# Loading images by rows of 1 KB and reordering the first loads in a one-core transformer layer

## The chip, the core and the metric

The kernel runs on one core of one Trainium2 chip. The core has five engines that run their own instruction lists and meet through semaphores: TensorE (PE, matrix products, with its weight loads shown as PEld), VectorE (DVE), ScalarE (ACT), GpSimd (POOL) and SyncE (SP), which here only issues transfers. Sixteen DMA engines move the data. The metric is the device time of one execution in microseconds (us), and the median of several runs stands for a kernel.

## The reference

Eight images of 128 x 512 are cut into patches of 8 x 8. Each patch becomes a token of 64 numbers, a bias and a position embedding are added, and one transformer layer follows: attention and a feed-forward part with eight experts, of which each token takes two.

```python
patches = xs.reshape(B, mp, PATCH, fp, PATCH).transpose(0, 1, 3, 2, 4).reshape(B, mp * fp, PATCH * PATCH)
h = jnp.einsum('bnk,ek->bne', patches, W) + b + pos_embed
h = h + attention(layernorm(h), Wq, bq, Wk, bk, Wv, bv)
scores = layernorm(h) @ Wg + bg
_, idx = jax.lax.top_k(scores, 2)
h = h + sum_over_the_two_experts(gelu(layernorm(h) @ W1[e] + b1[e]) @ W2[e] + b2[e])
```

## The kernel before

The order is written out by hand, engine by engine, with semaphores between them. Work on tokens is cut into 8 groups of 128 patches for the embedding and the attention, and into 16 groups for the feed-forward part. The change touches only the start, before the first group.

The start goes like this. **Images.** `x` (2 MB) is loaded into `x_sb`, whose 128 partitions are (frame half `fh`, image, row block). `load_x` (L232) is called by SP for `fh` 0 and by ACT for `fh` 1, and each call issues four transfers: `part` 0 and 1 (the left and the right 16 patches of the half) times `q` 0 and 1 (images 0 to 3 and 4 to 7). A row of such a transfer is 128 floats, 512 B. **Regroup.** VectorE copies each of the eight pieces from `x_sb` to `x_pt` (`regroup_x`, L243), which puts the 8 x 8 numbers of a patch side by side. Each copy waits for its own transfer and counts up `x_ready[part]`. **Weights of the projections.** `tok_w`, `wq`, `wk`, `wv` go into `w_rows` by four transfers that POOL issues ahead of its memsets (L305). **TensorE.** It first runs 20 filler transposes of the identity (`keep_clock`, L819) once `ident` is there, waits for all four weights, transposes them (L825, `wt_ps`), runs 8 more fillers, and waits for `x_ready[0]` to reach 4. Then it transposes the patches in eight steps of four (L837); from step 4 on it needs `x_ready[1]`, and step 7 also needs the weights to be copied out of the bank that it overwrites (L545, L546). VectorE copies the even steps to `pt` (L551) and ACT the odd ones (L404). When all eight copies are done, TensorE makes the tokens of group 0 (`embed`, L850) and everything else follows from there. **Other loads.** SP's list goes on after its part of `x` with the token bias (`tokb_sb`), the position embedding (`posb`, rows of 256 B), the biases of the projections, and then the fourteen transfers of the feed-forward weights and constants (`ld_ffn`, L267 to L282). POOL adds `tokb_sb` to `posb` (L322), which VectorE needs for the first token group (L559). ACT reads the feed-forward weights for the first time at L463, in the sixth pass of the attention's loop.

Of the kernel before, what the change touches and what calls it, by code (L numbers as in the profile page):

```python
# [36 lines left out]
P = 128  # L37
R = 8
C = 1024
E = 64  # L40
NH = 8
# [28 lines left out]
def bass_vit_layer_kernel(nc, x, tok_w, tok_b, pos, wq, bq, wk, bk, wv, bv, wg, bg, w1, b1, w2, b2,  # L70
# [3 lines left out]
    with ExitStack() as ctx:  # L74
        def sb(name, shape, dt=F32):
            return ctx.enter_context(nc.sbuf_tensor(name, shape, dt))

        def sem(name):
            return ctx.enter_context(nc.semaphore(name))
# [3 lines left out]
        w_rows = sb("w_rows", [E, 4, 2, E])  # L83
        w_bd = sb("w_bd", [P, 4, P])
        tokb_sb = sb("tokb_sb", [P, E])
# [27 lines left out]
        x_sb = sb("x_sb", [P, 2, PATCH, 32, PATCH])  # L113
        x_pt = sb("x_pt", [P, 32, 2, PATCH, PATCH])
        pt = sb("pt", [P, 4, NH, P])
        posb = sb("posb", [P, NH, E])
# [54 lines left out]


        ld_ident, ld_w, ld_bias = sem("ld_ident"), sem("ld_w"), sem("ld_bias")
        ld_x = [[sem(f"ld_x{part}_{n}") for n in range(4)] for part in range(2)]
        x_ready = [sem("x_ready_left"), sem("x_ready_right")]
        ld_ffn, ld_qkb, ld_bv = sem("ld_ffn"), sem("ld_qkb"), sem("ld_bv")
        res_out, res_in = sem("res_out"), sem("res_in")
# [54 lines left out]
        def load_x(eng, fh):  # L232


            images = x.rearrange("(q b) o (m p) c -> q (b o m) p c", q=2, p=PATCH)
            for part in range(2):
                for q in range(2):
                    at = fh * 256 + part * 128
                    eng.dma_start(x_sb[fh * 64:(fh + 1) * 64, q, :, part * 16:(part + 1) * 16, :]
                                  .rearrange("m p f w -> m p (f w)"),  # L240
                                  images[q, :, :, at:at + 128]).then_inc(ld_x[part][2 * fh + q], 16)

        def regroup_x(eng, copy, part, fh, q):  # L243

            at, f = slice(fh * 64, (fh + 1) * 64), slice(part * 16, (part + 1) * 16)
            eng.wait_ge(ld_x[part][2 * fh + q], 16)
            copy(x_pt[at, f, q].rearrange("m f p w -> m p f w"), x_sb[at, q, :, f]).then_inc(x_ready[part], 1)

        def patches_out(t):

# [4 lines left out]
        @block.sync  # L255
        def _(sp):
            sp.dma_start(ident[:], c_ident).then_inc(ld_ident, 16)
            load_x(sp, 0)
            sp.dma_start(tokb_sb[:], tok_b.partition_broadcast(P)).then_inc(ld_bias, 16)
            sp.dma_start(posb[:], pos[0].rearrange("(g c) e -> c g e", g=NH)).then_inc(ld_bias, 16)  # L260
            sp.wait_ge(zeroed, 2)
            for n, b in enumerate((bq, bk)):
                for row in range(2):
                    sp.dma_start(bias_raw[row:row + 1, n, :], b.rearrange("(a e) -> a e", a=1)).then_inc(ld_qkb, 16)
            sp.dma_start(bias_coef[:], c_bias).then_inc(ld_qkb, 16)
            sp.dma_start(bv_sb[:].rearrange("c h d -> c (h d)"), bv.partition_broadcast(P)).then_inc(ld_bv, 16)
            w1_in = w1.rearrange("x d h -> d x h")  # L267
            for half in range(2):
                sp.dma_start(w1_raw[half * E:(half + 1) * E], w1_in).then_inc(ld_ffn, 16)
            sp.dma_start(aug_raw[0:E].rearrange("d (x h) -> d x h", x=NX), w1_in).then_inc(ld_ffn, 16)  # L270
            sp.dma_start(aug_raw[E:E + 16], c_rows).then_inc(ld_ffn, 16)
            for n in range(2):
                sp.dma_start(aug_raw[E + 16 + n:E + 17 + n],
                             b1.rearrange("(a x) h -> a (x h)", a=1)).then_inc(ld_ffn, 16)
            for n in range(2):
                sp.dma_start(b2_raw[E + 8:E + 16, n * E:(n + 1) * E], b2).then_inc(ld_ffn, 16)
            sp.dma_start(coef[:], c_coef).then_inc(ld_ffn, 16)
            sp.dma_start(w2_sb[:], w2.rearrange("x h d -> h x d")).then_inc(ld_ffn, 16)
            for half in range(2):
                sp.dma_start(wg_raw[half * E:(half + 1) * E], wg).then_inc(ld_ffn, 16)  # L280
            sp.dma_start(bg_sb[:], bg.partition_broadcast(P)).then_inc(ld_ffn, 16)
            sp.dma_start(prio[:], c_prio).then_inc(ld_ffn, 16)  # L282

            res_rows = h_dram.rearrange("(g c) f -> g c f", g=NH)
            with sp.Fori(0, NH) as g:
                sp.wait_ge(h_ready, g + 1)
                sp.dma_start(res_rows[g], h_sb[:, g, :]).then_inc(res_out, 16)

            sp.wait_ge(res_out, 16 * NH)
            sp.dma_start(h2[:].rearrange("a j r e -> a (j r e)"),  # L290
                         h_dram.rearrange("(a j) f -> a (j f)", j=8)).then_inc(res_in, 16)

            out_v = out.rearrange("r (a j) e -> j a r e", j=8)
            with sp.Fori(0, NG // 2) as j:
                for half in range(2):
                    sp.wait_ge(out_ready, 2 * j + half + 1)
                    sp.dma_start(out_v[j, :, GT * half:GT * (half + 1), :],
                                 o_sb[:, 2 * j + half, :].rearrange("a (r e) -> a r e", r=GT)).then_inc(stored[half], 16)
            for half in range(2):
                sp.wait_ge(stored[half], 16 * (NG // 2))  # L300
# [1 line left out]

        @block.gpsimd
        def _(pool):
            for n, w in enumerate((tok_w, wq, wk, wv)):  # L305
                pool.dma_start(w_rows[:, n], w.unsqueeze(1).to_broadcast([E, 2, E])).then_inc(ld_w, 16)
            nc.gpsimd.memset(bias_raw[:], 0.0).then_inc(zeroed, 1)
            nc.gpsimd.memset(b2_raw[:], 0.0).then_inc(zeroed, 1)
            nc.gpsimd.memset(w_bd[:], 0.0).then_inc(zeroed, 1)
# [8 lines left out]
            nc.gpsimd.memset(bias_sel[0:2, :].bitcast(F32), 1.0).then_inc(zeroed, 1)  # L318
            pool.wait_ge(zeroed, 10)

            pool.wait_ge(ld_bias, 16 * 2)
            nc.gpsimd.tensor_tensor(posb[:], posb[:], tokb_sb[:].unsqueeze(1).to_broadcast([P, NH, E]),  # L322
                                    ALU.add).then_inc(posb_ready, 1)
            def centre1(g):
# [71 lines left out]

        @block.scalar
        def _(act):
            load_x(act, 1)

            for t in range(1, 8, 2):
                act.wait_ge(pt_ps, t + 1)
# [131 lines left out]
        @block.vector  # L534
        def _(dve):
            chain = Chain(dve, dve_chain)
            for part in range(2):
                for q in range(2):
                    for fh in (1, 0):
                        regroup_x(dve, nc.vector.tensor_copy, part, fh, q)  # L540

            dve.wait_ge(zeroed, 4)
            dve.wait_ge(wt_ps, 1)
# [270 lines left out]
        def _(pe):  # L814
            def keep_clock(n, bank):


                for _ in range(n):
                    nc.tensor.transpose(ps[:, bank, 384:512], ident[:], ident[:])  # L819
# [9 lines left out]
            for t in range(8):  # L829
                if t == 0:  # L830
                    keep_clock(8, 0)
                if t % 4 == 0:
                    pe.wait_ge(x_ready[t // 4], 4)
                if t == 7:
                    pe.wait_ge(wbd_ready, 2)
                for f in range(4):
                    mm = nc.tensor.transpose(ps[:, t, f * P:(f + 1) * P],  # L837
                                             x_pt[:, 4 * t + f].rearrange("m q p w -> m (q p w)"), ident[:])
                mm.then_inc(pt_ps, 1)
# [261 lines left out]
```

## Time and profile before

| | us |
|---|---|
| median of 3 runs | 271.51 (271.25 to 271.8) |
| span of the profiled execution | 270.0 |
| PE busy in the span | 247.7 (92%) |
| DVE busy | 180.6 (67%) |
| ACT busy | 143.9 (53%) |
| POOL busy | 82.2 (30%) |

The profile gives the span between the first and the last instruction of one execution. What lies around it is the difference to the device time, 271.51 - 270.0 = 1.5 us. A matmul's busy time holds its whole passage through the pipelined array, so a busy PE is not one at its peak. "PEclk" is the clock that was granted to TensorE, 1.00 for 2.4 GHz and 0.50 for 1.2 GHz. The time from the issue of a transfer to its landing ends when its semaphore is complete.

### The profile page before, as it was taken

What the parts mean: (1) busy time and instruction counts of PE and PEld (TensorE: products, weight loads), DVE (VectorE), ACT (ScalarE), POOL (GpSimd) and SP (SyncE); (2) the same over time, 40 slices, a digit from 0 to 9 for tenths busy, and PEclk for the clock granted to TensorE, in tenths of its full rate; (3) what the DMA queues carried; (4) which work ended last, traced back from release to release, by engine and by line L of the source; (5) the groups of instructions that cost most, each with busy time, mean ns of one, the idle gap of its engine ahead of it and who ended that gap; (6) DMA issues with size and microseconds to landing.
All of it is one profiled execution on the core that took longest, in us unless ns stands there. A gap on an engine that the chain in (4) does not pass through costs nothing.

```text
span 270.0 us, 4983 instructions
## 1 busy us (share of the span) xinstructions
PE 247.7 (92%) x1544; PEld 159.5 (59%) x1544; DVE 180.6 (67%) x539; ACT 143.9 (53%) x263; POOL 82.2 (30%) x98
## 2 busy tenths in 40 slices
PE   6388689999999867999999999999999999999993
PEld 5277679999998867544544455445445444444440
DVE  1587279999997577766866776776776686665222
ACT  1061144557855723567457557656656647646540
POOL 8112536567762540332033033033023123110000
PEclk9779799999999997999999999999999999999999
DMA  7991011100153000000000000000000000000101
GB/s 140 234 180 46 37 39 40 41 13 32 39 184 167 2 0 4 1 0 19 2 19 19 0 19 19 0 19 19 15 5 19 19 0 19 19 1 19 23 0 39
DMA packets 18959, 10.25 MB, mean 38 GB/s; under 512 B 11950, under 2 KB 17710, under 8 KB 18816
## 3 DMA queue, kind: packets, MB, share of 16 engines
q1 hardware_dynamic: 16704, 8.88, 13.4%
q10 hardware_dynamic: 2112, 1.05, 2.0%
q8 instruction: 9, 0.15, 0.3%
q0 software_dynamic: 128, 0.13, 0.2%
q14 instruction: 6, 0.05, 0.1%
HBM read 5.86 MB, written 4.19 MB: 37 GB/s over the span
## 4 chain that ended last, share of the span: by engine, by line
PE 65%; DVE 15%; POOL 6%; ACT 5%; issue 4%; DMA 3%; DVEq 0%; POOLq 0%
PE ps L999 24%; PE ps L991 13%; PE ps L992 11%; PE ps L1011 4%; DMA w_rows<-in_L_attn_Wv_dram 3%; PE ps L976 3%; PE ps L819 2%; POOL xc L328 2%; PE ps L969 2%; DVE s L581 2%; DVE kdiag L617 2%; ACT x_sb L412 2%; DVE qmax L593 2%; DVE s L566 2%; DVE h_sb L559 1%
## 5 line engine op out<-in xcount | busy, mean ns | idle before, releaser
L503 ACT ACTIVATE hid<-ps 128x1024 f32<-128x1024 f32 x64 | 65.5, 1023 | 48.7 <-PE ps L992 47.3
L999 PE MATMUL ps<-hid,w_sb 128*64 128x512 f32 x256 | 69.0, 618 | 0.1
L991 PE MATMUL ps<-xhl,w_hh 128*128 128x512 f32 x128 | 56.4, 440 | 1.3 <-ACT xm L493 1.3
L992 PE MATMUL ps<-xm,w_aug 82*128 82x512 f32 x128 | 50.5, 395 | 0.0
L363 POOL TENSOR_TENSOR rstd<-var,minus_half 128x4 f32<-128x4 f32 x16 | 16.1, 1007 | 108.7 <-DVE var L719 103.5
L991 PEld LDWEIGHTS ps<-xhl,w_hh 128*128 128x128 f32 x128 | 24.3, 190 | 19.0 <-ACT hid L503 13.0
L999 PEld LDWEIGHTS ps<-hid,w_sb 128*64 128x64 f32 x256 | 12.6, 134 | 23.7 <-issue 22.7
L870 PE MATMUL ps<-w_bd,x_pt 128*128 128x128 f32 x192 | 26.7, 285 | 0.0
L870 PEld LDWEIGHTS ps<-w_bd,x_pt 128*128 128x128 f32 x192 | 26.0, 201 | 0.7
L992 PEld LDWEIGHTS ps<-xm,w_aug 82*128 82x128 f32 x128 | 24.4, 191 | 2.8
L493 ACT ACTIVATE xm<-ps 18x128 fp32r<-18x128 f32 x64 | 17.1, 267 | 14.2 <-PE ps L982 13.6
L726 DVE TENSOR_TENSOR xhl<-ps,xhl 64x256 fp32r<-64x256 f32 x32 | 13.5, 423 | 12.0 <-ACT xhl L488 11.4
L819 PE MATMUL ps<-ident 128*128 128x128 f32 x124 | 19.0, 323 | 2.7 <-DMA ident<-const_ident_dram 2.7
L819 PEld LDWEIGHTS ps<-ident 128*128 128x128 f32 x124 | 17.8, 170 | 2.8 <-DMA ident<-const_ident_dram 2.7
L757 DVE COPY ys<-ps 128x512 f32<-128x512 f32 x16 | 11.1, 692 | 12.3 <-PE ps L999 12.3
L344 POOL TENSOR_TENSOR rstd<-var,minus_half 128x8 f32<-128x8 f32 x8 | 13.2, 1653 | 14.3 <-DVE var L585 14.3
L976 PEld LDWEIGHTS ps<-wg_hl,xhl 128*128 128x128 f32 x64 | 8.4, 190 | 12.9 <-DVE xhl L726 12.8
L763 DVE TENSOR_TENSOR osum<-ps,h 128x256 f32<-128x256 f32 x16 | 6.8, 425 | 12.4 <-PE ps L1011 12.4
L1011 PEld LDWEIGHTS ps<-ident,ys 128*128 128x128 f32 x64 | 6.7, 140 | 13.8 <-issue 12.2
L488 ACT ACTIVATE xhl<-ps 64x256 fp32r<-64x256 f32 x32 | 12.0, 374 | 2.8 <-PE ps L969 2.4
L718 DVE TENSOR_REDUCE s2b<-sq 128x4 f32<-128x256 f32 x16 | 6.7, 420 | 10.1 <-ACT sq L483 10.1
L376 POOL CAST xm<-xhl 64x512 fp32r<-64x512 f32 x16 | 9.6, 602 | 8.7 <-PE ps L992 8.7
(112 smaller groups left out, 396.5 us busy)
## 6 DMA issues: line engine op xcount, KB each, us to landing
residual_by_patch<-h_sb SPq DMA_DIRECT2D x8, 256.0 KB, 2.0
h<-residual_by_patch SPq DMA_DIRECT2D x1, 2048.0 KB, 8.0
out_dram<-xc SPq DMA_DIRECT2D x16, 128.0 KB, 2.0
x_sb<-in_x_dram ACTq DMA_DIRECT2D x4, 256.0 KB, 7.7
x_sb<-in_x_dram SPq DMA_DIRECT2D x4, 256.0 KB, 8.9
w_raw<-in_L_ffn_W_dram SPq DMA_DIRECT2D x2, 256.0 KB
posb<-in_L_tok_pos_embed_dram SPq DMA_DIRECT2D x1, 256.0 KB, 10.4
aug_raw<-in_L_ffn_W_dram SPq DMA_DIRECT2D x1, 256.0 KB
```

What stands on the lines that cost most here:

```text
L344: nc.gpsimd.tensor_tensor(rstd[:, g, :], var[:, g, :], minus_half[:], ALU.pow).then_inc(rstd_ready, 1)
L363: nc.gpsimd.tensor_tensor(rstd2[:, p], var2[:, p], minus_half[:, 0:GT], ALU.pow)\
L493: ins = nc.scalar.activation(xm[p][E:KM, t * P:(t + 1) * P], ps[32 * t:32 * t + NM, B_GATE, 0:P], ACT.Copy)
L503: nc.scalar.activation(hid[:, pair % 2], ps[:, at:at + 2, :], ACT.Gelu).then_inc(hid_ready, 1)
L726: nc.vector.tensor_tensor(tiles(xhl[p][E:P], odd), tiles_ps(odd), tiles(xhl[p][0:E], odd).bitcast(F32), ALU.subtract).then_inc(xhl_ready, 1)
L819: nc.tensor.transpose(ps[:, bank, 384:512], ident[:], ident[:])
L870: mm = nc.tensor.matmul(ps[:, bank, b * P:(b + 1) * P], xnt[:, g, b, :], w_bd[:, n, :], start=not bias, stop=(not bias or b == 3), skip_gr ...
L976: mm = nc.tensor.matmul(ps[:, B_GATE, t * 2 * NX:(t + 1) * 2 * NX], xhl[p][:, t * P:(t + 1) * P], wg_hl[:], start=True, stop=True)
L991: nc.tensor.matmul(ps[:, bank, :], w1_hh[:, e, :], xhl[p][:], start=True, stop=False)
L992: mm = nc.tensor.matmul(ps[:, bank, :], w_aug[:, e * HID:(e + 1) * HID], xm[p][:], start=False, stop=True)
L999: mm = nc.tensor.matmul(ps[k * E:(k + 1) * E, B_DOWN, :], w2_sb[:, 2 * pair + k, :], hid[:, pair % 2, k, :], start=False, stop=(pair == 3) ...
L1011: mm = nc.tensor.transpose(ps[:, B_YT, t * P:(t + 1) * P], ys[:, p, t * P:(t + 1) * P], ident[:])
```

## The change

The images come in four transfers and not in eight: each takes the 256 frames of a half, so that a row is 1 KB, and the left and the right part land together. The four weight transfers move from POOL's list to the head of ACT's, ahead of ACT's part of `x`. The token bias moves from SP's list to the end of ACT's first loads, with a semaphore of its own. The feed-forward weights are held back: SP waits for all of `x` before it issues them. The regroup takes four copies over all 128 partitions, each waiting for two transfers; VectorE makes the two of the left part and ACT the two of the right part.

```diff
-            for part in range(2):
-                for q in range(2):
-                    at = fh * 256 + part * 128
-                    eng.dma_start(x_sb[fh * 64:(fh + 1) * 64, q, :, part * 16:(part + 1) * 16, :]
-                                  .rearrange("m p f w -> m p (f w)"),
-                                  images[q, :, :, at:at + 128]).then_inc(ld_x[part][2 * fh + q], 16)
+            for q in range(2):
+                eng.dma_start(x_sb[fh * 64:(fh + 1) * 64, q].rearrange("m p f w -> m p (f w)"),
+                              images[q, :, :, fh * 256:(fh + 1) * 256]).then_inc(ld_x[2 * fh + q], 16)
-        def regroup_x(eng, copy, part, fh, q):
-            at, f = slice(fh * 64, (fh + 1) * 64), slice(part * 16, (part + 1) * 16)
-            eng.wait_ge(ld_x[part][2 * fh + q], 16)
-            copy(x_pt[at, f, q].rearrange("m f p w -> m p f w"), x_sb[at, q, :, f]).then_inc(x_ready[part], 1)
+        def regroup_x(eng, copy, part, q):
+            f = slice(part * 16, (part + 1) * 16)
+            for fh in range(2):
+                eng.wait_ge(ld_x[2 * fh + q], 16)
+            copy(x_pt[:, f, q].rearrange("m f p w -> m p f w"), x_sb[:, q, :, f]).then_inc(x_ready[part], 1)
...
         def _(sp):
             sp.dma_start(ident[:], c_ident).then_inc(ld_ident, 16)
             load_x(sp, 0)
-            sp.dma_start(tokb_sb[:], tok_b.partition_broadcast(P)).then_inc(ld_bias, 16)
-            sp.dma_start(posb[:], pos[0].rearrange("(g c) e -> c g e", g=NH)).then_inc(ld_bias, 16)
+            sp.dma_start(posb[:], pos[0].rearrange("(g c) e -> c g e", g=NH)).then_inc(ld_pos, 16)
...
+            for n in range(4):
+                sp.wait_ge(ld_x[n], 16)
             w1_in = w1.rearrange("x d h -> d x h")
...
         def _(pool):
-            for n, w in enumerate((tok_w, wq, wk, wv)):
-                pool.dma_start(w_rows[:, n], w.unsqueeze(1).to_broadcast([E, 2, E])).then_inc(ld_w, 16)
...
-            pool.wait_ge(ld_bias, 16 * 2)
+            pool.wait_ge(ld_bias, 16)
+            pool.wait_ge(ld_pos, 16)
...
         def _(act):
+            for n, w in enumerate((tok_w, wq, wk, wv)):
+                act.dma_start(w_rows[:, n], w.unsqueeze(1).to_broadcast([E, 2, E])).then_inc(ld_w, 16)
             load_x(act, 1)
+            act.dma_start(tokb_sb[:], tok_b.partition_broadcast(P)).then_inc(ld_bias, 16)
+
+            for q in range(2):
+                regroup_x(act, nc.scalar.copy, 1, q)
...
             chain = Chain(dve, dve_chain)
-            for part in range(2):
-                for q in range(2):
-                    for fh in (1, 0):
-                        regroup_x(dve, nc.vector.tensor_copy, part, fh, q)
+            for q in range(2):
+                regroup_x(dve, nc.vector.tensor_copy, 0, q)
...
                 if t % 4 == 0:
-                    pe.wait_ge(x_ready[t // 4], 4)
+                    pe.wait_ge(x_ready[t // 4], 2)
```

The head of ACT's list, with the semaphores that each instruction waits for. Before:

```order
L397 UNCONDITIONAL_BRANCH [waits barrier_Pool_Activation_PE_DVE_SP_release]
L239 DMA x_sb<-in_x_dram 64x8x128 x4
L404 ACT_TABLE_LOAD
L404 ACTIVATE pt<-ps 128x4x2x64 [waits pt_ps] x4
L407 ACTIVATE bias_round<-bias_raw 128x128 [waits ld_qkb]
L408 ACTIVATE bias_part<-bias_raw,bias_coef 128x128
```

Now (`ld_x0` and `ld_x1` are SP's halves of the images 0 to 3 and 4 to 7, `ld_x2` and `ld_x3` ACT's):

```order
L399 DMA w_rows<-in_L_tok_W_dram 64x2x64
L399 DMA w_rows<-in_L_attn_Wq_dram 64x2x64
L399 DMA w_rows<-in_L_attn_Wk_dram 64x2x64
L399 DMA w_rows<-in_L_attn_Wv_dram 64x2x64
L238 DMA x_sb<-in_x_dram 64x8x256 x2
L401 DMA tokb_sb<-in_L_tok_b_dram 128x64
L246 ACT_TABLE_LOAD [waits ld_x2]
L246 COPY x_pt<-x_sb 128x8x16x8 [waits ld_x0]
L246 COPY x_pt<-x_sb 128x8x16x8 [waits ld_x3,ld_x1]
L409 ACTIVATE pt<-ps 128x4x2x64 [waits pt_ps] x4
```

ACT has seven transfers to issue and not four, two copies come ahead of its first copy of patches, and its table load now stands behind a wait for a transfer. On SP, before:

```order
L239 DMA x_sb<-in_x_dram 64x8x128 x4
L259 DMA tokb_sb<-in_L_tok_b_dram 128x64
L260 DMA posb<-in_L_tok_pos_embed_dram 128x8x64
L264 DMA bias_raw<-in_L_attn_bq_dram 1x64 [waits zeroed]
L264 DMA bias_raw<-in_L_attn_bq_dram 1x64
L264 DMA bias_raw<-in_L_attn_bk_dram 1x64 x2
L265 DMA bias_coef<-const_bias_dram 128x2
L266 DMA bv_sb<-in_L_attn_bv_dram 128x64
L269 DMA w_raw<-in_L_ffn_W_dram 64x8x128 x2
```

Now:

```order
L238 DMA x_sb<-in_x_dram 64x8x256 x2
L258 DMA posb<-in_L_tok_pos_embed_dram 128x8x64
L262 DMA bias_raw<-in_L_attn_bq_dram 1x64 [waits zeroed]
L262 DMA bias_raw<-in_L_attn_bq_dram 1x64
L262 DMA bias_raw<-in_L_attn_bk_dram 1x64 x2
L263 DMA bias_coef<-const_bias_dram 128x2
L264 DMA bv_sb<-in_L_attn_bv_dram 128x64
L269 DMA w_raw<-in_L_ffn_W_dram 64x8x128 x2 [waits ld_x2,ld_x3,ld_x1,ld_x0]
```

SP comes to the position embedding two transfers of `x` and the token bias earlier, and the first feed-forward transfer now waits for all of `x`.

## Rows read from the trace of the kernel before

**Rows 1.** The chain that ended last, 0 to 24 us: start, us, what
```profile
3.20 8.25 DMA w_rows<-in_L_attn_Wv_dram
11.50 0.69 PE ps L825 x4
12.19 1.90 PE ps L819 x8
14.08 3.12 PE ps L837 x16
17.22 2.80 ACT pt L404 x3
20.07 1.17 PE ps L850 x8
```

**Rows 2.** Timeline, 0 to 24 us: start, us, engine, line, operation, what it waited for
```profile
2.67 4.24 PE L819 MATMUL ps<-ident 128*128 128x128 f32 x20 [2.67 <-DMA ident<-const_ident_dram]
1.21 2.65 SPq L239 DMA_DIRECT2D x_sb<-in_x_dram  x4
9.94 0.69 DVE L247 COPY x_pt<-x_sb 64x1024 f32<-64x1024 f32 x1 [1.35 <-DMA x_sb<-in_x_dram]
11.72 1.43 SPq L269 DMA_DIRECT2D w_raw<-in_L_ffn_W_dram  x2
13.88 5.06 PE L837 MATMUL ps<-ident,x_pt 128*128 128x128 f32 x32
14.05 0.69 DVE L247 COPY x_pt<-x_sb 64x1024 f32<-64x1024 f32 x1 [0.34 <-DMA x_sb<-in_x_dram]
15.56 4.00 DVE L551 COPY pt<-ps 128x512 f32<-128x512 f32 x4
15.65 1.28 POOL L322 TENSOR_TENSOR posb<-posb,tokb_sb 128x512 f32<-128x512 f32 x1 [7.93 <-DMA posb<-in_L_tok_pos_embed_dram]
21.33 0.69 DVE L559 TENSOR_TENSOR h_sb<-ps,posb 128x512 f32<-128x512 f32 x1 [1.77 <-PE ps L850]
23.07 3.44 PE L819 MATMUL ps<-ident 128*128 128x128 f32 x30
```

**Rows 3.** Stretches (us): PE busy, granted clock, DMA share, GB/s moved
```profile
core 0: us, PE busy (x), PEclk, DMA share, GB/s
4.00:7.00 3.00, 2.91 (x15) 1.00 1.17 192
9.00:12.00 3.00, 0.50 (x4) 0.65 1.22 272
23.00:24.00 1.00, 1.00 (x12) 1.00 0.77 262
79.50:83.50 4.00, 3.64 (x51) 1.00 0.97 414
```

**Rows 4.** More stretches in the same columns, cut where the granted clock changes
```profile
6.91:9.90 2.99, 0.00 (x0) 1.00 1.22 237
9.90:11.50 1.60, 0.00 (x1) 0.50 1.21 267
11.50:16.70 5.20, 5.20 (x26) 0.50 1.26 197
30.38:33.79 3.41, 3.41 (x16) 0.50 0.00 0
102.06:105.47 3.41, 3.41 (x18) 0.50 0.02 5
```

**Rows 5.** Timeline of ACT, 60 to 66 us
```profile
63.63 1.04 ACT L463 ACTIVATE w_hh<-w_raw 128x1024 fp32r<-128x1024 f32 x1
```

**Rows 6.** Lines of 0 to 23 us: busy, mean ns, idle before
```profile
L404 ACT ACT_TABLE_LOAD x1 | 1.3, 1283 | 3.5 <-issue 3.5
```

**Rows 7.** The chain that ended last, 88 to 110 us
```profile
101.83 4.50 PE ps L819 x26
```

More of the change, by code:

```diff
@@ L173, in bass_vit_layer_kernel @@
         ld_ident, ld_w, ld_bias = sem("ld_ident"), sem("ld_w"), sem("ld_bias")
-        ld_x = [[sem(f"ld_x{part}_{n}") for n in range(4)] for part in range(2)]
+        ld_x = [sem(f"ld_x{n}") for n in range(4)]
+        ld_pos = sem("ld_pos")
         x_ready = [sem("x_ready_left"), sem("x_ready_right")]
```

## The prediction

> **What bounds the kernel now.** I read the chain of waits first, because the change touches only the first 20 us, and what counts there is which wait ends last. In [rows 1] the chain starts with the last projection weight, issued by POOL at 3.20 and landed at 11.45. Then come TensorE's four weight transposes, 8 fillers, the patch transposes, ACT's last copies of patches, and at 20.07 the first embedding. From there on every engine works for the next token groups and none of the changed loads is waited for, so the gain or loss of the change is how far 20.07 moves, plus what the moved clock makes of the rest. The timeline [rows 2] shows what the chain hides. The left part of the images is regrouped at 9.94 + 0.69 = 10.63, so TensorE could have begun patches then; it began at 13.88 because of the weights. The last right-hand copy ends at 14.05 + 0.69 = 14.74, and TensorE needs that only at 17.2. So the weights bound the start, and the images come second. Third I read the clock. In [rows 4] TensorE stands still from 6.91, the granted clock falls to 0.50 (1.2 GHz) at 9.90, and it is back at 1.00 only at 16.70, 5.2 us after work began again. The first half of the patch transposes runs at the low clock.
>
> **Weights ahead of x.** The four weight transfers leave POOL and open ACT's list. ACT issues its first transfer at about the time SP does, and SP's four 64-partition transfers take 2.65 us, 0.66 each [rows 2]. Four weight issues of at most that are over by 0.8 + 2.6 = 3.4. In the trace the identity, a transfer of half that size, is there at 2.67, 1.9 after its issue. I put the last weight at about 5.5, and say 8.5 at the latest. TensorE's first filler ends at 6.91 [rows 2], and the weight transposes and 8 fillers take 0.69 + 1.90 = 2.6 at the low clock [rows 1]. They are done by 9.5, and by 11.1 in the late case. The weights leave the chain. What is late next is the image, which now has to wait behind 0.13 MB of weights, and the left part no longer comes early: both parts land together. POOL loses 2.6 us of issuing and has its memsets done sooner, which nobody waits for.
>
> **The images.** The time T at which all of x has landed is the main term. To be moved are 2.10 MB of x, 0.13 of weights and 0.07 of identity, 2.29 MB, from about 2.0 on. No row shows loads with 1 KB rows. From below: before, 512 B rows ran at 192 GB/s while POOL's transfers and memsets were under way and at 272 when they were nearly over [rows 3], over 2 to 12 us 222 on average. From above: stores with 2 KB rows moved 262 GB/s at a DMA share of 0.77, so 340 at a full share, and the reload with 16 KB rows moved 414 [rows 3]. The data then takes 2.29/0.222 = 10.3 us or 2.29/0.340 = 6.7. I take 290, just above the 272 of 512 B rows undisturbed, since POOL's transfers are gone and rows are longer: 7.9. To this comes a tail: before, most of 2.3 MB had been moved by 12 yet the last piece landed at 14.05 at the latest, because the position embedding is queued behind x and the DMA engines do not run level. I allow 1.0. T = 2.0 + 7.9 + 1.0 = 10.9, with 9.7 and 13.3 as ends.
>
> The Trainium skill ("DMA: Bandwidth & Descriptors", Specifications) gives 512 B as the smallest transfer that reaches line rate. By this rule 1 KB rows gain nothing over 512 B. In [rows 3] rows of 512 B stay at 272 where long rows reach 414, so the trace speaks for some gain, though loads and stores differ. By the rule T would be 2.0 + 2.29/0.272 + 1.0 = 11.4, half a microsecond later than by my rate.
>
> **The regroup in four copies.** A VectorE copy of 64 x 1024 takes 0.69 [rows 2]. Time goes with the elements of a partition, so 128 x 1024 should take 0.69 too: the left part is ready at T + 0.75, as the copy for images 0 to 3 is done earlier. ACT has the right part. Its nearest row is a 128 x 1024 activation of 1.04 [rows 5]. Its table load of 1.28 [rows 6] now stands behind the wait for ACT's first half of x, which should land 2 us or more ahead of T. Then the right part is ready at T + 1.1; if that half lands with the rest, at T + 1.3 + 1.1 + 1.1 = T + 3.5. TensorE needs it after 16 transposes, T + 0.75 + 3.3 at the low clock (16 x 0.21) and T + 2.6 at the high one. So it costs nothing in the first case and at most 0.9 in the second. VectorE is freed for the weights' copies before the patch copies start.
>
> **Feed-forward weights held back.** SP issued the first at 11.72 anyway [rows 2], when x was nearly through. With T = 10.9 they go out about then. Queued behind the wait on SP are those fourteen transfers and then the residual stores. ACT reads the weights at 63.6 [rows 5], 40 us later, which covers it. I cost it at nothing. Position embedding and token bias land about T + 1, POOL's add takes 1.28 [rows 2], and the first use was 1.3 us after the embedding's start. Nothing.
>
> **The patch transposes.** TensorE starts them at s = T + 0.75 = 11.65, about 2 us after its fillers ended or more. At the low clock a 128-column transpose takes 4.24/20 = 0.21, at the high one 3.44/30 = 0.115 [rows 2]. The clock will have been lost in the pause or be lost soon, as it was before, and the question is when it returns. After 5.2 us, as in [rows 4]: 25 at the low clock, 7 at the high one, 6.0 us. After 2.2 us: 2.2 + 21.5 x 0.115 = 4.7. Before it was 5.06. I take 5.4. From the end of the transposes to the embedding lie 20.07 - 18.94 = 1.13, ACT's last copy. New start of the embedding: 11.65 + 5.4 + 1.13 = 18.2. Gain 1.9.
>
> **The rest of the chain.** Two later stretches run at the low clock, 30.38 to 33.79 and 102.06 to 105.47 [rows 4]. In the second, 26 fillers take 4.50 on the chain [rows 7] against 26 x 0.115 = 3.0. The whole of it is at its worst now; a shift of the work against the falls of the clock can only keep it or cut it, by up to 1.5, and the first stretch can move by as much either way. I take 0.3 off. Sum: 270.0 - 1.9 - 0.3 = 267.8 of span, and with the 1.5 around it, which is how the profiled run stands to the median of 271.51, **269.3 us**.
>
> **The rivals.** *A larger gain.* The images arrive by 9.7 and the clock holds or is back early: s = 10.45. ACT's and VectorE's copies then set the pace: 8 transposes 0.9, 0.3 to ACT's start, 2.8 + 1.07 for four copies [rows 1], embedding at 15.5. Gain 4.5 at the very end; with one of the two alone 3, time 267.0 to 268.4. For it speaks the rate of long rows, against it that the clock fell after every long pause. *No change.* T = 12.8: the rate of the whole start, 222 GB/s, is set by the memory and not by the packets. s = 13.55, embedding at 20.1 with 5.4 of transposes, time 271.2 with the 0.3. For it: only the mean of the trace. The Trainium skill's rule would be a milder form of it, and gives 269.8. *Slower.* TensorE falls to the low clock in a pause that is now longer, since its fillers end at 9 and no longer run up to the patches. With the return 5.2 us after the restart the embedding starts at s + 6.0 + 1.13, past the old 20.07 once s passes 12.94, that is T past 12.2. At T = 13.3 it is 21.2, 1.1 later, 272.6. Before, the late weights had one good side: the array was already busy for 2.4 us when the patches began. *The change does not do what it says.* Weights behind SP's images could still land late. To matter they must land after 8.9, with s at 11.65; then the gain shrinks by what they are late. I put this within the first forecast's spread.
>
> **How the numbers follow.** Forecast (gain 1 to 3.2) 0.57; larger gain 0.14; no change (gain up to 1.0, the smaller half under 0.5) 0.18; slower 0.11. The range reaches from 267.5, inside the larger gain, to 271.7, past no change. About 0.2% (0.54 us) is what a measurement of this kernel tells from no change. Of the no-change case 0.05 lies over that. Faster 0.76, same 0.14, slower 0.10.
>
> **What would show it.** Weight transposes right at 6.9, ahead of a pause of TensorE that ends with VectorE's copy. Four x landings, the last near 10.9, and a rate near 290 GB/s from 3 to 10 us. The clock's fall and return around the patches, 32 transposes in 4.7 to 6.0 us, and the embedding near 18.2. ACT's table load between the landings. Feed-forward issues at T. What would make it wrong: a rate below 230, a tail of x longer than 1 us, or a clock that stays low through all 32 transposes.

## The result and the profile after

The changed kernel takes 276.22 us (median of 4 runs, 276.04 to 277.75) against 271.45 (271.25 to 271.8). The ratio is 1.0185, 95% interval 1.0147 to 1.0224: slower by 4.8 us, where 269.3 was forecast. The profiled execution has a span of 274.5 and took 276.31.

The chain that ended last in the changed kernel, 0 to 45 us (start, us, what), answers to [rows 1]:

```profile
4.14 13.53 DMA x_sb<-in_x_dram
17.75 0.70 DVE x_pt L246
18.50 6.58 PE ps L840 x32
25.11 1.03 ACT pt L409
26.18 1.17 PE ps L853 x8
...
40.01 2.72 issue
42.77 1.05 POOL xc L327
```

The images have taken the weights' place, with a landing 13.5 us after the issue. The embedding starts at 26.18 and not at 20.07, 6.1 later. The timeline of the same stretch, with the columns of [rows 2]:

```profile
12.47 0.68 PE L828 MATMUL ps<-ident,w_rows 64*128 64x64 f32 x4 [5.21 <-DMA w_rows<-in_L_attn_Wv_dram]
15.30 1.28 ACT L246 ACT_TABLE_LOAD   x1 [15.30 <-DMA x_sb<-in_x_dram]
16.59 2.20 ACT L246 COPY x_pt<-x_sb 128x1024 f32<-128x1024 f32 x2
17.74 1.30 SPq L269 DMA_DIRECT2D w_raw<-in_L_ffn_W_dram  x2
17.75 0.69 DVE L246 COPY x_pt<-x_sb 128x1024 f32<-128x1024 f32 x1 [1.74 <-DMA x_sb<-in_x_dram]
```

Neither load did what the change says. The weights, issued earlier and at the head of a queue, reach TensorE at 12.47 and not at 11.50. All of x is there at 17.7, where the last right-hand piece stood at 14.05 before. The copies went as costed: 0.69 on VectorE, 1.05 each on ACT, table load 1.28.

Stretches of the changed kernel, with the columns of [rows 3] and [rows 4]:

```profile
4.00:7.00 3.00, 3.00 (x16) 1.00 1.17 200
7.00:10.00 3.00, 0.27 (x2) 1.00 1.28 174
10.00:15.00 5.00, 2.53 (x12) 0.57 1.18 197
18.50:24.40 5.90, 5.90 (x28) 0.50 0.94 189
36.80:40.20 3.40, 2.62 (x22) 1.00 0.00 0
```

In the first three stretches the DMA engines are as busy as before, but move 174 to 200 GB/s and never the 272 of [rows 3]. The DMA view of the changed kernel shows by queue what moved (q1 is SP's, q10 is ACT's; packets, MB, share of 16 engines), first for 4 to 7 us, then for 10 to 15:

```profile
q1 hardware_dynamic: 570, 0.57, 107.5%
q10 hardware_dynamic: 149, 0.03, 9.8%
...
q10 hardware_dynamic: 943, 0.93, 106.3%
q1 hardware_dynamic: 366, 0.05, 11.3%
```

SP's half of x goes first, nearly alone, while 30 KB of weights get through on ACT's queue in 3 us. ACT's half goes afterwards, alone as well. In the kernel before, the two halves alternate at first and are mixed later. Its DMA view, for 4 to 5, 5 to 6 and 10 to 11 us:

```profile
q1 hardware_dynamic: 307, 0.15, 84.6%
...
q10 hardware_dynamic: 31, 0.02, 11.1%
...
q10 hardware_dynamic: 322, 0.16, 102.1%
q1 hardware_dynamic: 41, 0.02, 10.0%
...
q10 hardware_dynamic: 255, 0.13, 61.0%
q1 hardware_dynamic: 258, 0.13, 59.4%
```

In the first two stretches nearly all that moves is one half, at 195 and 191 GB/s; in the third the shares are equal, at 262. So it is not enough that both halves are queued; they have to be under way together. That gives two questions: why do 32 KB transfers take so long at the head of a queue, and why does 0.93 MB with 1 KB rows take 5 us when nothing else moves?

### The profile page after: what moved, and what is told of

Its sections match the earlier page's. It is cut to its first block, busy times and chain, and to the rows that moved or that the text cites. A ratio compares the mean times of both kernels' runs of the same rounds, so it can differ in the third digit from the quotient of the medians.

```text
span 274.5 us, 4981 instructions
## 1 busy us (share of the span) xinstructions
PE 248.1 (90%) x1544; PEld 159.6 (58%) x1544; DVE 176.5 (64%) x533; ACT 146.4 (53%) x265; POOL 79.0 (29%) x94
## 4 chain that ended last, share of the span: by engine, by line
PE 65%; DVE 15%; POOL 5%; DMA 5%; ACT 4%; issue 3%; ACTq 1%; DVEq 0%; POOLq 0%
PE ps L1002 23%; PE ps L994 13%; PE ps L995 11%; DMA x_sb<-in_x_dram 5%; PE ps L1014 3%; PE ps L979 3%; PE ps L840 2%; POOL xc L327 2%; PE ps L972 2%; DVE s L584 2%; DVE kdiag L620 2%; ACT x_sb L417 2%; PE ps L822 2%; DVE qmax L596 2%; DVE s L569 2%
## 5 line engine op out<-in xcount | busy, mean ns | idle before, releaser
L508 ACT ACTIVATE hid<-ps 128x1024 f32<-128x1024 f32 x64 | 65.6, 1024 | 48.5 <-PE ps L995 47.2
L873 PE MATMUL ps<-w_bd,x_pt 128*128 128x128 f32 x192 | 25.2, 275 | 0.0
L873 PEld LDWEIGHTS ps<-w_bd,x_pt 128*128 128x128 f32 x192 | 24.6, 192 | 0.6
L729 DVE TENSOR_TENSOR xhl<-ps,xhl 64x256 fp32r<-64x256 f32 x32 | 13.5, 423 | 11.6 <-ACT xhl L493 11.1
L760 DVE COPY ys<-ps 128x512 f32<-128x512 f32 x16 | 11.1, 692 | 12.6 <-PE ps L1002 12.6
L343 POOL TENSOR_TENSOR rstd<-var,minus_half 128x8 f32<-128x8 f32 x8 | 13.2, 1653 | 17.7 <-DVE var L588 17.7
L1014 PEld LDWEIGHTS ps<-ident,ys 128*128 128x128 f32 x64 | 6.7, 140 | 13.8 <-issue 12.2
L246 DVE COPY x_pt<-x_sb 128x1024 f32<-128x1024 f32 x2 | 1.4, 694 | 17.1 <-DMA x_sb<-in_x_dram 17.1
## 6 DMA issues: line engine op xcount, KB each, us to landing
x_sb<-in_x_dram ACTq DMA_DIRECT2D x2, 512.0 KB, 12.6
```

Of the source, the lines that this page charges most:

```text
L343: nc.gpsimd.tensor_tensor(rstd[:, g, :], var[:, g, :], minus_half[:], ALU.pow).then_inc(rstd_ready, 1)
L508: nc.scalar.activation(hid[:, pair % 2], ps[:, at:at + 2, :], ACT.Gelu).then_inc(hid_ready, 1)
L729: nc.vector.tensor_tensor(tiles(xhl[p][E:P], odd), tiles_ps(odd), tiles(xhl[p][0:E], odd).bitcast(F32), ALU.subtract).then_inc(xhl_ready, 1)
L873: mm = nc.tensor.matmul(ps[:, bank, b * P:(b + 1) * P], xnt[:, g, b, :], w_bd[:, n, :], start=not bias, stop=(not bias or b == 3), skip_gr ...
L1014: mm = nc.tensor.transpose(ps[:, B_YT, t * P:(t + 1) * P], ys[:, p, t * P:(t + 1) * P], ident[:])
```

## First set of experiments: who waits for whom among the queues

The first theory I call turns: each DMA engine serves the queues in turn and takes its share of one whole transfer each time, so that a 32 KB transfer waits out a 512 KB one of the neighbour. The rival is bytes: the queues share by packets or bytes, and short rows are slow by themselves.

**Halving the neighbour's transfers.** The waits for x (not shown here) then count 32 and not 16.

```diff
-                eng.dma_start(x_sb[fh * 64:(fh + 1) * 64, q]...(ld_x[2 * fh + q], 16)
+                for part in range(2):
+                    at = fh * 256 + part * 128
+                    eng.dma_start(x_sb[fh * 64:(fh + 1) * 64, q, :, part * 16:(part + 1) * 16, :]...
+                                  images[q, :, :, at:at + 128]).then_inc(ld_x[2 * fh + q], 16)
```

> The changed kernel with each 512 KB transfer of x cut into two of 256 KB with 512 B rows; weights still ahead on ACT's list. Theory 'turns' (each DMA engine serves SP's and ACT's queue in turn, one whole transfer at a time, so that each 32 KB weight transfer waits out one transfer of SP): with turns half as long the last weight lands at about 7.5 to 9 instead of 12.4 us. Theory 'bytes' (the queues share by packets or bytes, and 256 B rows are slow by themselves): SP has the same bytes queued, the last weight lands at 12 to 13 as before. All of x lands at 14 to 17 in both; if 1 KB rows had brought anything, it is later here than the 17.7 of the changed kernel. Time 272.5 to 275 by turns, about 276 by bytes.

The last weight came at 8.6 instead of 12.5, with the same bytes queued on SP. In the view by tile of w_rows the landings (us from issue to landing) of the changed kernel stand first, those of this one second:

```profile
DMA to landing us min/median/max: 2.3/6.9/9.6
```

```profile
DMA to landing us min/median/max: 2.2/4.5/5.7
```

The first weight goes at once in both. The others take as long as the neighbour's transfers are big. This is what turns expects, and bytes does not. The edit halves the rows too, so that an engine's share is 32 rows of a transfer in both kernels, and it could not tell a turn of one transfer from a turn of 32 rows. The position embedding can: it has 64 rows of 256 B per engine, 1024 packets. The DMA view of the changed kernel for 8.4 to 9.6 us, after the third weight:

```profile
q1 hardware_dynamic: 688, 0.18, 126.7%
q10 hardware_dynamic: 45, 0.01, 7.1%
```

With those of the 0.8 us before, more than four fifths of its packets have gone by 9.6, but no more than 45 of the last weight's 128. So its turn was, as far as this shows, the whole transfer. All of x was there at 17.0, 0.7 earlier than with 1 KB rows, so the long rows had bought nothing. The time was 276.03 (two runs, ratio 1.017, 1.005 to 1.029), not the 272.5 to 275 I expected of turns. The patches began only 0.8 earlier, at 17.74, because x alone set their start, and early weights were of no use to it. The embedding started at 24.20, 2.0 earlier, since the clock came back sooner; yet this run took 277.32. Its clock is at 0.50 again from about 34.8 to 38.1, where the changed kernel has 1.00; the other run took 274.74. Two runs so far apart do not price the step.

**Where the weights are issued.** Back on POOL (a third queue), behind ACT's x, or ahead of SP's x:

```diff
         def _(pool):
+            for n, w in enumerate((tok_w, wq, wk, wv)):
+                pool.dma_start(w_rows[:, n], w.unsqueeze(1).to_broadcast([E, 2, E])).then_inc(ld_w, 16)
...
         def _(act):
-            for n, w in enumerate((tok_w, wq, wk, wv)):
-                act.dma_start(w_rows[:, n], w.unsqueeze(1).to_broadcast([E, 2, E])).then_inc(ld_w, 16)
```

> The changed kernel with the four weight transfers back at the head of POOL's list. Turns: ACT's half of x no longer waits behind three weights and so behind three transfers of SP, x is complete at about 13 instead of 17.7, the last weight lands at about 12, the embedding starts near 21 instead of 26.2, time about 272. Theory 'long rows or big transfers are slow': x stays at 16 or later, and the time at 275 to 276.

> The changed kernel with the weights on ACT's list behind ACT's two transfers of x and not ahead of them. Turns: x is complete at about 13, the weights then alternate with SP's position embedding and small biases and the last lands at 13 to 14.5, embedding near 22.5, time 272.5 to 273.5. Bytes: the same order for x, but the last weight at 16 or later, time 275.

> The changed kernel with the weights on SP's list behind the identity and ahead of SP's half of x. Turns: now two of the weights wait out ACT's two transfers of x, the last weight lands at about 8.5, SP's half of x then follows alone and x is complete at about 14, embedding near 22, time 272 to 273. Bytes: weights at 12 again, x complete at 17, time 276.

| weights issued by | last weight used at | x complete | embedding starts | time, us |
|---|---|---|---|---|
| POOL, kernel before | 11.50 | 14.05 | 20.07 | 271.45 |
| ACT, ahead of x (the change) | 12.47 | 17.7 | 26.18 | 276.22 |
| POOL | 11.69 | 13.52 | 20.00 | 272.11 |
| ACT, behind x | 14.35 | 13.61 | 23.15 | 275.01 |
| SP, ahead of x | 10.48 | 15.1 | 22.18 | 274.92 |

The row for POOL is the main one. With this one edit undone, and 1 KB rows, the hold and the four copies kept, x is complete at 13.52, the embedding starts at 20.00, and the time is 272.11, ratio 1.0032 (0.9994 to 1.0071). Moving the weights is thus nearly the whole loss; the 0.9 us that are left (against 271.18 measured beside it) are not told from nothing. Behind ACT's x all of x is there early again (13.61), but the weights come last of all. Ahead of SP's x they wait out ACT's two big turns, as turns has it, though at 10.5 and not 8.5. The last two times rest on two runs each, 2.5 and 2.1 us apart, and are 1.5 to 2 us over what I expected of them.

**One more transfer out of the way, and the hold undone.**

> The changed kernel with the position embedding issued by SP after its wait for x and not ahead of it. Turns: the fourth weight no longer waits out the position embedding's turn of about 1.6 us, last weight at 10.5 to 11, x complete at 15.7 to 16.5 instead of 17.7, time 274 to 275. Bytes, or a fixed rate of each queue: x at 17.7, 276.

```diff
-            sp.dma_start(posb[:], pos[0].rearrange("(g c) e -> c g e", g=NH)).then_inc(ld_pos, 16)
...
             for n in range(4):
                 sp.wait_ge(ld_x[n], 16)
+            sp.dma_start(posb[:], pos[0].rearrange("(g c) e -> c g e", g=NH)).then_inc(ld_pos, 16)
```

The last weight came at 10.86 and x at 15.94, 1.6 and 1.8 earlier, for 275.33 (two runs, 273.89 and 276.78). A transfer of another queue, which in the changed kernel is used at 17.96 at the earliest, had cost x its turn. The 1.8 of x stand against 17.75 and 17.65 in two kernels; the 1.6 are less sure, since the last weight came at 12.47 in the changed kernel and at 11.39 in the next one, with the same transfers up to there.

> The changed kernel without SP's wait for x ahead of the feed-forward weights. By my prediction, which costed the hold at nothing: same time, 276. Turns: SP issues the first feed-forward transfer at about 5.7, and transfers of 256 KB then take turns with ACT's two of x; the last x lands 2 to 4 us later, at 19.5 to 22, time 278 to 280.

```diff
-            for n in range(4):
-                sp.wait_ge(ld_x[n], 16)
```

The time stayed at 276.36 and the last x copy at 17.65, so what I expected of turns here was wrong, and the prediction's zero for the hold right. The timeline of SP in this kernel shows the reason:

```profile
5.17 0.39 SPq L263 DMA_DIRECT2D bias_coef<-const_bias_dram  x1
5.60 0.43 SPq L264 DMA_DIRECT2D bv_sb<-in_L_attn_bv_dram  x1
6.08 2.72 SPq L267 DMA_DIRECT2D w_raw<-in_L_ffn_W_dram  x2
```

The feed-forward transfer is issued at 6.08, but six small transfers stand ahead of it on SP, and by turns each is paired with one of ACT's. The first 512 B packets on SP's queue, which are the feed-forward weights, move at 13 in the trace. That the small transfers hold the big ones back, by the same mechanism that made the weights late, is argued from this order; no run moved them.

The Trainium skill says the same of the queues ("DMA: Bandwidth & Descriptors", Queues, rings and completion order): each DMA engine goes round the queues that have work and drains one packet from each, typically of about 9 to 17 descriptors and of 64 at most. A 512 KB transfer of x has 512 rows, so an engine's share is 32 descriptors if each row is one, and 64 for the position embedding. Turns of a whole transfer fit the ceiling and not the typical size. That turns exist, the 2.8 to 3.9 us by which halved transfers bring the last weight forward (8.59 against 11.39 and 12.47) bear out.

## Second set: why 0.93 MB take five microseconds

In the changed kernel each half moves at 197 to 200 GB/s when it is alone, and rows of 512 B did no worse. What the halves have in common is where they go: each writes 64 neighbouring partitions. The kernel before had 272 GB/s when both halves were under way together.

> The changed kernel with the same 2 MB of x in the same four transfers of 512 KB and 1 KB rows, on the same queues, but each spread over all 128 partitions of x_sb (four mel rows of every patch row) and not over 64. The images then stand in other places, so the tokens are not the reference's; the work is the same. Theory 'half the partitions' (a transfer that writes 64 partitions is held to about 195 GB/s whatever its rows, and only two mixed halves reach 270): the 5 us in which ACT's x runs alone move at 250 GB/s or more, x is complete 2 to 3.5 us sooner, at about 14 to 15.5, time 273 to 274.5. Theory 'reads are the limit': still 195 GB/s, x complete at 17 to 18, time 276. The last weight stays late in both, 10 to 12.5.

```diff
-            images = x.rearrange("(q b) o (m p) c -> q (b o m) p c", q=2, p=PATCH)
-            for q in range(2):
-                eng.dma_start(x_sb[fh * 64:(fh + 1) * 64, q]...
+            images = x.rearrange("b o (m p) c -> (b o m) p c", p=PATCH)
+            for half in range(2):
+                at = slice(half * 4, (half + 1) * 4)
+                eng.dma_start(x_sb[:, fh, at]..., images[:, at, fh * 256:(fh + 1) * 256]...
```

Stretch 4 to 7 us of this kernel, with the columns of [rows 3], where SP's queue carries nearly everything:

```profile
4.00:7.00 3.00, 3.00 (x15) 1.00 1.07 338
```

The same bytes and rows, on the same queue, move at 338 and not at 200. The last x copy starts at 12.6 instead of 17.75, and the time is 270.66, ratio 0.9969 (0.9928 to 1.001), with the weights still in their bad place. (This kernel does the same work, but its tokens are not the reference's.) My estimate for this had been too careful by 2 us.

**Even and odd partitions.** This one is kept in the reference's terms: the halves go to the even and the odd partitions.

```diff
-                eng.dma_start(x_sb[fh * 64:(fh + 1) * 64, q].rearrange("m p f w -> m p (f w)"),
+                eng.dma_start(x_sb[fh:P:2, q].rearrange("m p f w -> m p (f w)"),
...
-            return (pt[:].rearrange("k b g (m a f) -> k f a (b g m)", m=2, a=2)[:, 4 * t:4 * t + 4],
-                    ps[:, t, :].rearrange("k (f a c) -> k f a c", f=4, a=2))
+            return (pt[:].rearrange("k b g (m a f) -> k f (b g m a)", m=2, a=2)[:, 4 * t:4 * t + 4],
+                    ps[:, t, :].rearrange("k (f c) -> k f c", f=4))
```

> The changed kernel with one thing changed: the two frame halves take the even and the odd partitions of x_sb and not the lower and the upper 64 (the columns after the transposes are sorted to match, so that the result is the reference's). A transfer of x still writes 64 partitions with 1 KB rows on the same queues in the same order. Half the partitions: 64 partitions spread over all 128 are as good as 128, 320 to 340 GB/s, last weight at 9 to 10, x complete near 12.6, embedding near 20, time 270 to 271. If it is the count of partitions and not where they lie: x at 17.7, time 276.

```profile
4.00:7.00 3.00, 3.00 (x15) 1.00 1.13 324
```

It is not the number of partitions, which is 64 still, nor the read side, which is the same to the byte: it is where they lie. At 324 GB/s the last weight is used at 8.88, the last x copy starts at 12.00 and the embedding at 19.69. The time is 270.89, ratio 0.9988 (0.9962 to 1.0014). This alone takes back the 4.8 us, as the weights' move alone did. So the loss needs both: queue turns that send one half of x after the other, and halves that move at 200 GB/s when they are alone.

The Trainium skill has a rule for it ("SBUF — State Buffer", Door 1: The DMA port swizzle): a transfer's bandwidth depends on how many of 16 ports its partitions reach, and bit 6 of the partition number picks one of two ports. By it the lower 64 partitions reach half of the ports, every second partition reaches all of them, and an estimate from the page's total of 435 GB/s is 217; the runs show 200 at half and 324 to 338 at all.

## Third set: both causes removed

**Weights split between the two heads.** Two of the four on SP and two on ACT, ahead of x, so that they meet only each other.

```diff
         def _(sp):
+            for n, w in ((0, tok_w), (1, wq)):
+                sp.dma_start(w_rows[:, n], w.unsqueeze(1).to_broadcast([E, 2, E])).then_inc(ld_w, 16)
...
         def _(act):
-            for n, w in enumerate((tok_w, wq, wk, wv)):
+            for n, w in ((2, wk), (3, wv)):
```

> The changed kernel with two of the four weights at the head of SP's list and two at the head of ACT's. Turns: the weights meet only each other and the identity, none waits out a transfer of x but perhaps the last, the last weight lands at 5 to 8, x is complete at 13.5 to 14.5 since both halves alternate again, TensorE starts patches at about 14.7 after a long pause at the low clock, embedding near 21, time 271.5 to 273. Bytes: weights at 10 or later, time 274.

> The kernel before (eight transfers of x, eight copies by VectorE, nothing held back) with the weights taken from POOL, two at the head of SP's list and two at the head of ACT's. Turns: last weight at 5 to 7.5 instead of 11.45, left part of x regrouped at about 11, right part at 14.5 to 15, TensorE starts patches at about 11, waits a little for the right part, embedding at 17.5 to 19.5 instead of 20.07, time 269.5 to 271. If the early weights are worth nothing because x is late as well: 271.5.

In the first the landings of w_rows fall to this:

```profile
DMA to landing us min/median/max: 2.1/2.2/2.2
```

All four weights are there ahead of the first fillers' end; the last x copy starts at 14.46, the embedding at 22.19, time 272.50 (ratio 1.0056, 1.0018 to 1.0093). The second is the more telling. On the kernel before, early weights let TensorE begin patches at 11.06, 2.8 earlier, and yet the embedding starts at 20.16 and the time is 272.06, ratio 0.9991 (0.9953 to 1.0028), not the 269.5 to 271 I expected. Stretches of it, all engines (PE, PEld, DVE, ACT, POOL busy, then clock, DMA share, GB/s):

```profile
15.40:20.20 4.80, 3.69 (x17) 3.29 (x17) 4.32 (x6) 2.60 (x5) 1.27 (x1) 0.50 1.20 192
20.20:27.00 6.80, 5.95 (x26) 5.65 (x27) 3.82 (x8) 0.93 (x3) 0.84 (x1) 0.50 0.24 57
```

The second half of the patches waits for the right part of x and starts at 15.38, where it started at 17.20 before, so 1.8 of the 2.8 us were left by then. These went to the clock. It had fallen at 9.96 in the pause before the patches, and with one more pause between left and right part it stayed at 0.50 until 27.0; the kernel before had it back at 16.70 [rows 4]. These 16 transposes take 3.67, and took 1.74 before. This is one trace, of a run of 272.89. The runs behind the ratio reach from 269.65 to 272.89, and their mean clock from 0.98 down to 0.953, that of the traced run. Whether the quicker ones kept a part of the early start is not shown.

**All together.** Interleaved partitions and split weights, once with 1 KB rows, once with eight transfers of 512 B rows, left part first:

> The interleave kernel with two weights at the head of SP's list and two at the head of ACT's. Turns and half the partitions together: last weight ahead of 6, x complete near 10.5, patches from 11.3 after a pause of 3 us, embedding at 17 to 18.5, time 268.5 to 270.

> The same with eight transfers of x of 256 KB and 512 B rows, the left part ahead of the right, regrouped in four copies of 128 partitions. Left part landed near 7, right part near 10.5 to 12 (512 B rows may be slower than 330 GB/s). TensorE goes from the fillers into the patches at about 8.2 almost without a pause, embedding at 14.5 to 16.5, time 266 to 268, better than both kernels.

| | x complete (left, right) | patches from | embedding | time | ratio to before |
|---|---|---|---|---|---|
| 1 KB rows | 11.4 together | 12.15 | 18.34 | 269.94 | 0.9931 (0.9903 to 0.9958) |
| 512 B rows, left first | 9.6, 13.3 | 10.36 | 17.94 | 268.06 | 0.9889 (0.9852 to 0.9926) |

The second beats both kernels, by 3.0 us against before and by 8 against the change. It stays just short of 266 to 268. The timeline of its TensorE, ACT and VectorE shows what the start waits for:

```profile
9.61 0.69 DVE L248 COPY x_pt<-x_sb 128x1024 f32<-128x1024 f32 x1 [2.41 <-DMA x_sb<-in_x_dram]
10.36 1.97 PE L844 MATMUL ps<-ident,x_pt 128*128 128x128 f32 x16 [2.01 <-DVE x_pt L248]
10.97 1.28 ACT L248 ACT_TABLE_LOAD   x1 [10.97 <-DMA x_sb<-in_x_dram]
12.27 2.03 ACT L248 COPY x_pt<-x_sb 128x1024 f32<-128x1024 f32 x2
14.35 1.97 PE L844 MATMUL ps<-ident,x_pt 128*128 128x128 f32 x16 [2.03 <-ACT x_pt L248]
```

The left part is complete at 9.6 and not at 7. Its 1.05 MB alone take 3.6 us at the 289 GB/s that this kernel moved from 4 to 7 us; what held it for the rest of the time is not shown. Then TensorE waits 2.03 us for ACT's copies of the right part. The chain that ended last shows what is behind that wait:

```profile
4.61 8.62 DMA x_sb<-in_x_dram
13.26 1.04 ACT x_pt L248
14.30 3.60 ACT pt L413 x4
```

The last piece of x lands at 13.2, and ACT's second copy starts at once. The table load, 10.97 to 12.25, and the first copy were over by then, so they cost nothing here either. What the copy costs is its 1.04 against VectorE's 0.69. Copies of the right part by VectorE, which is free there, were not tried; they would also leave ACT free for its copies of patches, which follow on the chain.

## Why the prediction was wrong, point by point

The embedding started at 26.18 and not at 18.2, 8.0 later than forecast. Of that, 6.8 are the time at which all of x has landed (17.7 against T = 10.9), and 1.2 are the patch transposes (6.57 against 5.4). The clock gave back 1.5 where 0.3 was forecast. The step that failed is therefore T, and behind it the sharing of the DMA engines between the queues.

- **"The weights leave the chain", last weight at 5.5, "8.5 at the latest".** The times failed. The weights did leave the chain, but only because x was later still. It summed issue times and one landing, that of the identity, which is alone on the engines at that time. Used at 12.47. [Rows 1] held the hint: a 32 KB weight issued at 3.20 took 8.25 us while two other queues had 256 KB transfers. The prediction left it without a reason. The neighbours' transfers were doubled, and the turns with them.
- **"What is late next is the image, which now has to wait behind 0.13 MB of weights."** Right in kind, and mis-sized: priced by bytes (0.13 of 2.29 MB, about 0.5 us), where the price is by turns. ACT's x waited out SP's two transfers of x and the position embedding. The weights back on POOL give 13.52, 4.2 earlier; the position embedding out of the way gives 1.8 of that by itself.
- **x complete at T = 10.9, ends 9.7 and 13.3, from 290 GB/s.** Failed, and outside its own ends: 17.7. The lower bound of 222 GB/s was a mean that took in stretches with both halves mixed; with one half at a time it is 191 to 200. The row of 192 for 4 to 7 us in [rows 3], laid to POOL's transfers, was the one to bound it with. The bytes left out the 0.26 MB of the position embedding, which went ahead of ACT's half. The tail of 1.0 was too short as well: the changed kernel moved 22 GB/s from 16 to 17 us, so nearly all bytes were through by 16, and the last piece landed at 17.66. The upper bound of 340 agrees with 338 for all partitions by luck, since it came from stores and bounds another case.
- **1 KB rows give something over 512 B.** Within the limit of half the partitions they gave nothing (17.7 against 17.0). Over spread partitions there may be something in it: the last two kernels moved 305 and 336 GB/s with 1 KB rows and 289 and 301 with 512 B in 4 to 7 and 7 to 10 us, one trace each, and the size of the transfers changed too. By the rule of the Trainium skill ("DMA: Bandwidth & Descriptors", Specifications) that 512 B reach line rate, T would have been 11.4. That was as far from 17.7 as my own T, because neither had the cause.
- **The regroup costs nothing.** Right here. 0.69 and 1.05 as costed, and the right part was ready ahead of its use. In the fastest version the right part's copy is on the chain with 1.04.
- **The hold costs nothing.** Right, for the cover named and for one that was not: small transfers ahead.
- **The patch transposes, 5.4 at the middle, 6.0 with a late clock.** Longer than either: 6.57. The clock was at 0.50 from 10.74 to 24.39, back 5.9 us after the patches began, and 28 of 32 transposes ran under it, at 0.21 each. The prediction has 0.21 for the low clock too, but by luck: its source, the 20 fillers of [rows 2], ran at a granted clock of 1.00 from 4 to 7 us [rows 3].
- **The rest of the chain, -0.3.** Sign right, size wrong. The 26 fillers take 4.50 at 106.42 as they did at 101.83 [rows 7]. But the earlier low stretch of [rows 4], 30.38 to 33.79, is gone: 36.80 to 40.20 runs at 1.00, the waiting entry at 40.01 is 2.72, and 42.77 stands only 4.6 after the old 38.21. So the start lost 6.1 and the clock gave back 1.5, which leaves the 4.5 between the spans.
- **The slower rival** (a long pause, the clock low through the patches, decided from T past 12.2) named the mechanism at the end of the loss but capped T at 13.3; it was given 0.11. With T = 17.7 its own sum puts the embedding at 25.6, close to the 26.18 measured. "The change does not do what it says" had the weights' half of the cause and was folded away without a price.

## What to carry to other kernels

Price a small transfer by the transfers of the other queues that are under way, not by its own bytes: put what is wanted first at the head of every queue, not in a row at the head of one. Let each transfer reach all parts of the partitions. To queue transfers to the two halves at the same time is not enough, as the kernel before shows with 191 GB/s from 5 to 6 us. And when weights and data are swapped in a start, follow what TensorE's clock does in the new pause, since it can eat most of an earlier start.

## What the runs showed of the hardware that I had not expected

- A transfer into the lower or the upper 64 partitions moved at 197 to 200 GB/s when alone, the same transfer into every second partition at 324, and over all 128 at 338.
- Four 32 KB transfers needed up to 9.6 us from issue to landing at the head of ACT's queue beside 512 KB transfers of SP, up to 5.7 beside 256 KB ones, and 2.2 when both queues began with small ones.
- The patch transposes started 2.8 us earlier in one kernel with nothing gained at the median; in its trace the granted clock stayed at 0.50 from 9.96 to 27.0.
